# Log decay of two token tiles from one stacked product, gates summed into transposed rows, v centred by projection

### What does this kernel compute?

```python
x = x + xattn(layernorm(x), ctx, ctx)
x = x + ffn(layernorm(x))

def xattn(q, k, v):
    qkv = concatenate([q, k, v], axis=-1)
    ig = qkv @ igate_kernel + igate_bias
    log_f = log_sigmoid(qkv @ fgate_kernel + fgate_bias)
    cs = cumsum(log_f, axis=-1)                              # over the 64 tokens
    log_D = where(tril, cs[:, None] - cs[None, :] + ig[None, :], -inf)
    m = max(log_D, axis=-1)
    C = (q @ k.T / sqrt(16)) * exp(log_D - m)                # per sequence and head, 64x64
    h = C / (maximum(abs(sum(C)), exp(-m)) + 1e-6) @ v
    return (h - mean(h)) * rsqrt(var(h) + 1e-6) * outnorm_weight    # per head

def ffn(x):                                                  # a norm and a mix, then 2 of 8 experts
    n = layer_norm(x, g1, be1); x = x + n + n @ mix_w + mix_b
    n = layer_norm(x, g2, be2)
    combine = top2(softmax(n @ router_w))
    return x + sum_e combine_e * (silu(n @ w1[e] + b1[e]) @ w2[e] + b2[e])
```

### What was edited?

The log decay of a tile comes from the mask's product and one product of two stacked fp32r operands of 128 rows: rows 0 to 63 of one side hold the two parts of a and of the other the head's mask, rows 64 to 127 the selector and the two parts of the top. A stack holds two tiles (`a_side`, `top_side`). The gates are summed by TensorE straight into transposed rows (`to_rows`), the biases come in by a product, and v is centred by a product with `proj`. ScalarE takes over the first two w_hi and three of the four masked copies of q; GpSimd fills the constant halves of the two sides.

```diff
-FILL_WARM, FILL_C, FILL_Q, FILL_GATES, FILL_HEADS, FILL_NORMS, FILL_Z, FILL_ROUTE, FILL_UP = 18, 2, 3, 5, 19, 1, 1, 4, 3
+FILL_WARM, FILL_C, FILL_GATES, FILL_LN, FILL_HEADS, FILL_NORMS, FILL_Z, FILL_ROUTE, FILL_UP = 18, 1, 1, 2, 19, 1, 1, 4, 3
...
+            pool.wait_ge(s["v_h8"], 2)
+            pool.tensor_scalar(a_side[64:128].rearrange("p q a b t -> p q (a b) t"),
+                               m4[64:128, None, :, None].to_broadcast([64, 4, 4, S]), 1.0, None, ALU.mult
+                               ).then_inc(s["c_sides"], 1)
+            pool.wait_ge(s["c_sides"], 1)
+            for q in range(4):
+                pool.tensor_scalar(top_side[0:64, q], h8[0:64, :, None].to_broadcast([64, NH, S]), 1.0, None, ALU.mult
+                                   ).then_inc(s["c_sides"], 1)
+            pool.wait_ge(s["c_sides"], 5)
+            pool.wait_ge(s["c_zero"], 1)
             for b in range(2):
                 pool.memset(v2[64 * b:64 * b + 64, :, :, b, DH:DH + 1], 1.0).then_inc(s["c_v2zero"], 1)
...
+            rsqrt_guess(0, 1, NT)
             for a in range(2):
                 act.wait_ge(s["t_ctx"], 4 * (a + 1))
                 act.activation(c_t[:, 4 * a:4 * a + 4].rearrange("p j b t -> p (j b t)"), ps[:, 2 + a, :],
                                ACT.Copy).then_inc(s["a_ct"], 1)
-                if a == 0:
-                    rsqrt_guess(0, 1, NT)
...
-            act.wait_ge(s["v_absf"], 1)
+            def q_diag(half, h):
+
+                act.wait_ge(s["a_q"], 2)
+                act.wait_ge(s["c_small"], 3)
+                for jp in range(2):
+                    j2 = slice(4 * jp + 2 * half, 4 * jp + 2 * half + 2)
+                    act.activation(qd[:, j2, :, h], q_t[:, j2], ACT.Copy, scale=e2[:, h:h + 1]
+                                   ).then_inc(s["a_qd"], 1)
+
+            def place_v(b):
+
+                rows = slice(64 * b, 64 * b + 64)
+                act.wait_ge(s["t_v"], 2)
+                act.wait_ge(s["c_v2zero"], 2)
+                act.activation(v2[rows, 4:8, :, b, 0:DH], ps[rows, 1, :].rearrange("p (j h d) -> p j h d", h=NH, d=DH),
+                               ACT.Copy).then_inc(s["a_v2b"], 1)
+
+            q_diag(0, 0)
+            act.wait_ge(s["t_gates"], NT)
+            act.activation(absf[:], ps[:, 4, 0:128].rearrange("p (j g) -> p j g", g=16)[:, :, 0:8], ACT.Abs
+                           ).then_inc(s["a_abs"], 1)
+            act.wait_ge(s["a_abs"], 1)
             act.activation(ef[:], absf[:], ACT.Exp, scale=-1.0).then_inc(s["a_exp"], 1)
             act.wait_ge(s["a_exp"], 1)
             act.activation(lnf[:], ef[:], ACT.Ln, bias=1.0).then_inc(s["a_ln"], 1)
-            for b in range(2):
-                rows = slice(64 * b, 64 * b + 64)
-                act.wait_ge(s["v_a"], b + 1)
-                act.activation(a_hi[rows, :], a_blk[rows, b], ACT.Copy).then_inc(s["a_ahi"], 1)
-            act.wait_ge(s["t_cs"], 1)
-            act.wait_ge(s["v_a"], 2)
-            act.wait_ge(s["c_blkzero"], 2)
-            for b in range(2):
-                act.activation(c_blk[64 * b:64 * b + 64, b, :], ps[64 * b:64 * b + 64, 6, 0:64],
-                               ACT.Copy).then_inc(s["a_cblk"], 1)
-
+            place_v(0)
+
+            act.wait_ge(s["t_at"], 1)
+            act.activation(a_parts[0:64].rearrange("p q t -> p (q t)"), ps[0:64, 6, 0:256], ACT.Copy
+                           ).then_inc(s["a_aparts"], 1)
+            act.wait_ge(s["v_alo"], 1)
+            act.wait_ge(s["v_h8"], 2)
+            for a in range(2):
+                for b in range(2):
+                    act.activation(a_side[0:64, :, a, b], a_parts[0:64].bitcast(F32), ACT.Copy,
+                                   scale=m4[0:64, 2 * a + b:2 * a + b + 1]).then_inc(s["a_aside"], 1)
+            place_v(1)
             act.wait_ge(s["t_vecs"], 1)
-            act.activation(vecs_t[:], ps[:, 1, 256:256 + NVEC], ACT.Copy).then_inc(s["a_vecs"], 1)
-            act.wait_ge(s["c_pick"], 1)
-            act.activation(pick_r[:], pick[:], ACT.Copy).then_inc(s["a_id"], 1)
+            act.activation(vecs_t[:], ps[:, 7, 448:448 + NVEC], ACT.Copy).then_inc(s["a_vecs"], 1)
...
+
+            def w_high(slot):
+
+                act.wait_ge(ld_raw[slot], 32)
+                act.activation(w_hi[:, slot, :], raw[:, slot, :], ACT.Copy).then_inc(s["whi"], 1)
...
                 if n == 6:
                     rsqrt_guess(1, 2, 32)
                 decay(n)
-                if n == 0:
+                if n == 1:
 
                     act.wait_ge(s["t_em"], 2)
-                    act.activation(em[:].rearrange("p jh b h -> p b jh h"),
-                                   ps[:, 7, 384:448].rearrange("p (b jh h) -> p b jh h", b=2, h=NH),
-                                   ACT.Exp, scale=-1.0).then_inc(s["a_em"], 1)
+                    act.activation(em[:].rearrange("p jh b h -> p (jh b h)"), ps[:, 7, 384:448], ACT.Exp
+                                   ).then_inc(s["a_em"], 1)
+                if n in (1, 2):
+                    q_diag(1, n - 1)
+                if n in (3, 5):
+                    w_high(n // 2 - 1)
                 if n == 4:
                     squares(0)
...
+            for t in (ig_blk, nl_blk):
+                dve.memset(t[:], 0.0).then_inc(s["c_blkzero"], 1)
+            dve.wait_ge(s["c_ident"], 1)
+            dve.tensor_reduce(h8[:], ident[:].rearrange("p (k h) -> p h k", h=NH), axis=AX.X, op=ALU.add
+                              ).then_inc(s["v_h8"], 1)
+            dve.tensor_reduce(m4[:], ident[:].rearrange("p (k g h) -> p g k h", k=4, g=4), axis=AX.XY, op=ALU.add
+                              ).then_inc(s["v_h8"], 1)
             dve.memset(v2[:], 0.0).then_inc(s["c_zero"], 1)
 
             for j in range(NT):
+                if j == 4:
+                    dve.wait_ge(s["c_small"], 3)
+                    dve.scalar_tensor_tensor(out=proj[:].rearrange("p (h d) -> p h d", d=DH),
+                                             in0=e8[:, :, None].to_broadcast([128, NH, DH]), scalar=-DH ** -0.5,
+                                             in1=ident[:].rearrange("p (h d) -> p h d", d=DH), op0=ALU.mult,
+                                             op1=ALU.add).then_inc(s["v_proj"], 1)
...
-            for a in range(2):
-                dve.wait_ge(ld_ctx[a], 16)
-            dve.tensor_reduce(vsum[:].rearrange("p j h -> p (j h)"), cx.rearrange("p j (h d) -> p (j h) d", d=DH),
-                              axis=AX.X, op=ALU.add).then_inc(s["v_vsum"], 1)
-            dve.wait_ge(s["v_vsum"], 1)
-            dve.tensor_scalar(vmean[:], vsum[:], 1.0 / DH, None, ALU.mult).then_inc(s["v_vmean"], 1)
-
-            def centre_v(b):
-
-                dve.wait_ge(s["v_vmean"], 1)
-                dve.wait_ge(s["c_v2zero"], 2)
+            dve.wait_ge(s["t_v"], 1)
+            dve.wait_ge(s["c_v2zero"], 2)
+            for b in range(2):
                 rows = slice(64 * b, 64 * b + 64)
-                dve.tensor_tensor(v2[rows, :, :, b, 0:DH], cx[rows].rearrange("p j (h d) -> p j h d", d=DH),
-                                  vmean[rows, :, :, None].to_broadcast([64, NT, NH, DH]), ALU.subtract
-                                  ).then_inc(s["v_vsum"], 1)
-
-            centre_v(0)
+                dve.tensor_copy(v2[rows, 0:4, :, b, 0:DH], ps[rows, 5, :].rearrange("p (j h d) -> p j h d", h=NH, d=DH)
+                                ).then_inc(s["v_v2a"], 1)
...
@@ -625,46 +643,59 @@
                     dve.tensor_scalar(qd[:, j2, :, h], q_t[:, j2], e2[:, h:h + 1], None, ALU.mult
                                       ).then_inc(s["v_qd"], 1)
 
-            dve.wait_ge(s["t_gates"], NT)
-            dve.tensor_tensor(gates[:], ps[:, 4, 0:128].rearrange("p (j g) -> p j g", g=16),
-                              gbias[:, None, :].to_broadcast([128, NT, 16]), ALU.add).then_inc(s["v_gates"], 1)
-            dve.wait_ge(s["v_gates"], 1)
-            dve.scalar_tensor_tensor(out=absf[:], in0=gates[:, :, 0:8], scalar=-1.0, in1=gates[:, :, 0:8],
-                                     op0=ALU.mult, op1=ALU.max).then_inc(s["v_absf"], 1)
-            q_diag(0, 0)
-            dve.wait_ge(s["a_ln"], 1)
-            dve.scalar_tensor_tensor(out=logf[:], in0=gates[:, :, 0:8], scalar=0.0, in1=lnf[:], op0=ALU.min,
-                                     op1=ALU.subtract).then_inc(s["v_logf"], 1)
-            dve.wait_ge(s["c_masks"], 3)
-            dve.tensor_reduce(h8[:], head_of_row[:], axis=AX.X, op=ALU.add).then_inc(s["v_h8"], 1)
-            q_diag(0, 1)
-
-            dve.wait_ge(s["t_cs"], 1)
+            dve.wait_ge(s["a_abs"], 1)
+            g = ps[:, 4, 0:128].rearrange("p (j g) -> p j g", g=16)
+            dve.wait_ge(s["c_blkzero"], 2)
             for b in range(2):
                 rows = slice(64 * b, 64 * b + 64)
-                dve.tensor_tensor(a_blk[rows, b].rearrange("p (j h) -> p j h", h=NH), gates[rows, :, 8:16],
```

(203 more changed lines are left out.)

94 lines of the change are left out of this document (42 added, 52 removed).

### Where does the old version spend its time?

How to read it: one execution, slowest core, us unless ns; L and a number is a source line. 1 busy time by engine, 2 the same in 40 slices (tenths; PEclk the granted TensorE clock), 3 DMA queues, 4 the chain that set the end, 5 groups by cost and what they waited for, 6 DMA issues and landing times.

```text
span 161.3 us, 2649 instructions
## 1 busy us (share of the span) xinstructions
PE 148.3 (92%) x927; PEld 109.5 (68%) x927; DVE 121.6 (75%) x267; ACT 95.6 (59%) x132; POOL 32.7 (20%) x42
## 2 busy tenths in 40 slices
PE   7978799998999899699999899899899899999970
PEld 2465567777478567478888688688687688688850
DVE  6869779695988768837667957948958957958791
ACT  4063532341464979975777777767768768668600
POOL 3650005502064000000802302303203205000000
PEclk9999999999999999999999999999999999999998
DMA  4994000440000000001998220310400000000006
GB/s 119 235 221 128 2 4 0 134 130 0 2 0 6 0 0 0 0 0 22 415 415 327 69 65 0 94 40 0 113 17 0 0 0 0 0 0 2 0 0 130
DMA packets 11540, 10.84 MB, mean 67 GB/s; under 512 B 1749, under 2 KB 10242, under 8 KB 11274
## 3 DMA queue, kind: packets, MB, share of 16 engines
q1 hardware_dynamic: 10474, 10.19, 21.9%
q10 hardware_dynamic: 1056, 0.52, 1.2%
HBM read 10.15 MB, written 0.56 MB: 66 GB/s over the span
## 4 chain that ended last, share of the span: by engine, by line
PE 56%; DVE 22%; ACT 11%; issue 7%; DVEq 1%; ACTq 0%
DVE h_lo L866 11%; PE ps L1263 6%; PE ps L1265 6%; PE ps L1264 5%; PE ps L1093 5%; PE ps L1005 4%; PE ps L1012 4%; ACT h_hi L518 4%; PE ps L1186 4%; PE ps L1187 4%; PE ps L1188 4%; DVE part_all L918 2%; PE ps L1074 2%; ACT h_f L514 2%; PE ps L1152 2%
## 5 line engine op out<-in xcount | busy, mean ns | idle before, releaser
L866 DVE TENSOR_TENSOR h_lo<-h_f,h_hi 128x1024 fp32r<-128x1024 f32 x30 | 43.4, 1448 | 13.9 <-ACT h_hi L518 13.9
L514 ACT ACTIVATE h_f<-ps,b_now 128x1024 f32<-128x1024 f32 x30 | 33.6, 1121 | 22.7 <-PE ps L1188 17.4
L360 POOL TENSOR_TENSOR w_lo<-raw,w_hi 128x1024 fp32r<-128x1024 f32 x8 | 20.2, 2528 | 86.2 <-DVE w_hi L688 86.2
L518 ACT ACTIVATE h_hi<-ps,b_now 128x1024 fp32r<-128x1024 f32 x30 | 33.3, 1111 | 0.0
L1263 PE MATMUL ps<-h_hi,w_hi 128*128 128x512 f32 x64 | 26.1, 408 | 2.0 <-DVE h_lo L866 2.0
L1186 PE MATMUL ps<-n_hi,w_hi 128*128 128x512 f32 x64 | 25.5, 398 | 1.4 <-ACT h_hi L518 1.4
L1265 PE MATMUL ps<-h_lo,w_hi 128*128 128x512 f32 x64 | 25.3, 396 | 0.0
L1187 PE MATMUL ps<-n_hi,w_lo 128*128 128x512 f32 x64 | 25.2, 394 | 0.0
L1264 PE MATMUL ps<-h_hi,w_lo 128*128 128x512 f32 x64 | 25.2, 393 | 0.0
L1188 PE MATMUL ps<-n_lo,w_hi 128*128 128x512 f32 x64 | 25.0, 390 | 0.0
L1263 PEld LDWEIGHTS ps<-h_hi,w_hi 128*128 128x128 f32 x64 | 12.0, 188 | 6.9 <-DVE h_lo L866 4.1
(11 more groups left out here) (188 smaller groups left out, 194.6 us busy)
## 6 DMA issues: line engine op xcount, KB each, us to landing
raw<-in_L_ffn_w SPq DMA_DIRECT2D x16, 256.0 KB, 3.1
comb_all<-comb_dram SPq DMA_DIRECT2D x1, 3072.0 KB, 12.3
comb_all<-comb_dram SPq DMA_DIRECT2D x1, 1024.0 KB, 5.3
comb_all<-in_ctx ACTq DMA_DIRECT2D x2, 256.0 KB, 5.2
comb_all<-in_x SPq DMA_DIRECT2D x2, 256.0 KB, 4.4
x<-in_x SPq DMA_DIRECT2D x2, 256.0 KB, 5.6
out<-y SPq DMA_DIRECT2D x4, 128.0 KB, 2.5
onw<-n_L_xattn_outnorm_weight SPq DMA_DIRECT2D x1, 64.0 KB, 3.6
```

Source lines behind the costliest of these rows:

```text
L360: pool.tensor_tensor(w_lo[:, slot, :], raw[:, slot, :], w_hi[:, slot, :].bitcast(F32), ALU.subtract).then_inc(s["p_wlo"], 1)
L514: act.activation(h_f[:, g % 2, :], src, ACT.Silu, bias=bias)
L518: act.activation(h_hi[:, g % 4, :], src, ACT.Silu, bias=bias).then_inc(s["a_hi"], 1)
L866: dve.tensor_tensor(h_lo[:, g % 4, :], h_f[:, g % 2, :], h_hi[:, g % 4, :].bitcast(F32), ALU.subtract).then_inc(s["v_lo"], 1)
```

### How fast was the old version?

| what | value |
|---|---|
| median of 3 runs | 162.27 us (162.02 to 162.95) |
| the profiled execution's own time, its span | 163.01 us, 161.3 us |
| granted TensorE clock, mean | 0.997 |
| TensorE busy in the span | 148.3 us (92%) |
| VectorE, ScalarE, GpSimd busy | 121.6, 95.6, 32.7 us |
| busy from 20 to 40 us: TensorE, VectorE, ScalarE, GpSimd | 19.58, 15.68, 6.08, 5.99 us |
| busy from 40 to 56 us: TensorE, VectorE, ScalarE, GpSimd | 15.54, 13.59, 9.71, 4.70 us |

### What was predicted before the run?

TensorE was taken to bound the kernel from about 20 to 40 us. Log decays saving 5.4 us, less 2 given back in the loop, plus 0.7 gained ahead, made 4.1 us: 158.2 us, range 156.3 to 160.8.

### What happened to the run time?

Change in run time: +3.9%.

The changed kernel takes 168.66 us (median of 4 runs, 167.72 to 169.74), the kernel before 162.2 us beside it. The ratio is 1.0392, with a 95% interval of 1.031 to 1.0474: clearly slower. The profiled execution took 169.34 us, with a span of 167.5 us against 161.3.

A forecast was written before the change was run, and what follows sets the result against it.

The forecast's parts named there:

- A tile's log decay costs 0.68 us less, 5.4 us over eight.: TensorE's tile loop: two of five products remain, 0.64 us a tile instead of 1.32.
- Two us are given back in the loop.: Tile loop: VectorE becomes the limit in places and w_hi copies stand between ScalarE exponentials, costing 2 us.
- 0.7 us gained ahead of the loop.: Before the loop: gates ready about 1 us sooner, partly eaten by small products and ScalarE copies; 0.7 us net.
- the far case: GpSimd's constant fills at 4 ns a column: v2, gates and first exponential some 6 us late, end near 164 us.
- The strongest way to the other side, near 164 us, by late fills.: GpSimd fills 3,072 columns before v2's ones, delaying gates some 6 us; slower by over 0.5% had chance 0.07.
- What follows the loop is unchanged, so the shift reaches the end.: From the second half's norm on: untouched chain and experts, so starting about 4.1 us earlier ends 4.1 us earlier.

The follow-up runs named there:

- the three edits: Changed kernel with v2's ones ahead of GpSimd's fills, unread products in TensorE's two 0.6 us gaps, and earlier w_hi copies: 167.69 us, ratio 1.0249.

### Why was the prediction wrong?

The forecast was 158.2 us, with 156.3 to 160.8 as the range; the kernel took 168.66, against 162.2 before. The main cause is TensorE's clock. After gaps in TensorE's work it was at 1.2 GHz from 24.0 to 37.6 us, which is 13.6 of the 21.6 us of the loop over the tiles. The stretch from the first products with v to the sixth log decay took 13.3 us, against 8.2 for the same products in a kernel where the clock stayed up: 5.1 us. It was low again from 44.4 to 47.8 us, for about 1.1 us more. The second cause is a hold: VectorE's small instructions take some 2 us beside GpSimd's subtraction `w_lo`, and TensorE then stands. The two are tied, as the hold opens gaps behind which the clock falls. None of the edits got back to the kernel before: with products that nobody reads put into the three gaps ahead of the loop the ratio to the kernel before went from 1.039 to 1.025, with `w_lo` moved away from the norm of the first heads to 1.019, and with both and the ones of v2 moved ahead to 1.025, though the loop then held 2.4 GHz up to 33.5 us. Only when the two `w_lo` subtractions were left out as well did two executions of four come out under it. The split into microseconds compares traces stretch by stretch and is no measurement of one cause at a time.

- **"A tile's log decay costs 0.68 us less, 5.4 us over eight."** The size was right at 2.4 GHz: with the clock kept up, a tile takes 1.60 us and not 2.38, which is 0.78 less. The step that failed is the silent one, that TensorE would keep that clock. I never looked at what holds it up. The clock fell after gaps of 1.46, 0.60 and 0.62 us that TensorE had ahead of the loop. With products that nobody reads put into them the loop ran at 2.4 GHz up to 41.7 us; with only the longest gap taken away it still fell, at 23.6 us. The kernel before, with five such products left out and so one gap of 1.62 us there, fell too, at 15.1 us, and took 164.29 against 162.47 us. So the products that nobody reads, which the change cut from ten to four between the first transposes and the log decay, carried time. Whether they do it by closing gaps or by being wide, no run separates. The Trainium skill, "TensorE: Matmul & The Clock Gate", section "HAM oscillation — how this bites in real kernels", tells of such a loss in a loop that waits for a DMA between its pieces and so starts each piece cold. The traces here agree in kind only, with the low level behind gaps and 2.82 against 1.60 us a tile: the waits are for other engines, and one fall lasts over several tiles.

- **"Two us are given back in the loop."** Where neither clock nor hold disturbs it, about right: with the clock kept up and no `w_lo` in it, the loop takes 14.9 us against 18.0 before, 3.1 us less. Six of the eight log decays lie in it, 4.7 us at 0.78 each, so 1.6 were given back. What the step left out is GpSimd's `w_lo`, which holds VectorE. Moving w_hi to ScalarE put the second `w_lo` (2.35 us) under the norm of the first heads, and a VectorE product of 32 columns took 2.06 us in place of 0.18, ending 0.05 us after it. TensorE stood for 2.57 us, and its clock fell again. Gap and fall cost 1.6 and 1.1 us. The row was there to be seen before: a copy of four columns took 1.96 us beside a `w_lo` in the old kernel. I took it for idle time. It was idle time there: with the two subtractions left out, the kernel before took 162.81 us, ratio 0.9997. The Trainium skill, "SBUF — State Buffer", section "Who interferes with whom", says that a VectorE instruction with two inputs in SBUF contends with a GpSimd one that reads SBUF, over ports that the two engines share, and that one with at most one such input, outside the two-port modes, does not. The traces agree: `rs_t` and `hv` (the latter with the gaps filled) have two such inputs and took 2.06 and 2.34 us beside `w_lo`, while `cmat`, with one input in PSUM, took 0.69 us when it ran wholly beside a `w_lo`, with the three edits together.

- **"0.7 us gained ahead of the loop."** Wrong way: 1.8 us lost. The loop started at 24.01 us and not at 22.25 (21.71 in the old kernel with its subtractions left out, so this start moves by half a microsecond from profile to profile), although two of the eight log decays lie ahead of it and were counted as a gain. GpSimd's fills of 3,072 columns took 8.8 us, 2.9 ns a column, and the ones of v2 stood behind them; with the ones ahead, the start came back by 1.1 us, to 22.9. I had priced this path only as the far case, at 4 ns a column and 6 us, and put it at nothing in the sum. The other 0.7 us (1.2 against the start at 21.71) remain in every version. The first exponential comes no earlier (20.80 us with the ones ahead, 20.71 before), as ScalarE has the four copies of the a side and a copy of v ahead of it, and the eight small products of the running top with the two beside them take 1.6 us ahead of the first values, where two products took 0.3.

- **The strongest way to the other side, near 164 us, by late fills.** It came in part, 1.1 us, but the larger part was the clock, which the forecast named nowhere. With 88% on faster, it was far too sure.

- **What follows the loop is unchanged, so the shift reaches the end.** Right for the shift: with the clock kept up and `w_lo` left out, the values ended 2.5 us earlier than before and the span was 2.5 us shorter; against the old kernel with `w_lo` left out both are 1.9. In the change as it is, the second half's norm started 5.1 us later (45.65 against 40.54), and the 19 products behind the loop, at the low clock for part of their time, added 1.1 of the 6.2 us by which the span grew.

Without both costs, and with the low parts of two experts' weights left out, the changed kernel took 160.7 us in two of four executions, against a median of 162.73 beside it, which is 1.2% faster and not the 2.5% of the forecast; the other two took 163.5 and 163.7. With all its work, no version got under the kernel before. When `w_lo` was moved behind the loop, it held VectorE for 4.6 us there, and the kernel took 166.03 us.

### What carries over to other kernels?

When a change takes work from TensorE, look at the gaps that it opens, not at the busy time it saves: with less to do TensorE waits more. Here its clock was at half for 7 to 24 us behind one gap of 1.6 us, or two of 0.6, though not behind every such gap: two of 0.49 and 0.69 us inside the loop, 2.8 us apart, left it up. Before an engine's work is moved in time, list what runs beside it on the others. A long GpSimd operation next to a tiny VectorE one that takes ten times its usual time is a hold, even where it costs nothing yet. Edits that each mend a fault may have to be made together, since each alone only moves the wait: three edits that should have brought the ratio under 1 brought it from 1.039 to 1.025.

### What did the runs show of the hardware that was not expected?

- Two gaps of 0.59 and 0.62 us, with some products between, were followed by a fall to 1.2 GHz about 2.9 us behind the second (gaps between 19.0 and 20.7 us, fall at 23.6, with the ones moved ahead). The distance differs: the change as it is fell 2.2 us behind its last gap, the kernel before with five products left out just as its gap of 1.62 us ended, and the kernel with the three edits 0.6 us ahead of the end of its gap of 3.08 us. Gaps of 0.49 and 0.69 us, ending at 28.26 and 31.77 us, were followed by no fall in the kernel without w_lo.
- How long the clock stays down differs widely for the same loop: 13.6 us in the change as it is, 24 us with the ones moved ahead or with w_hi earlier, though TensorE had no gap over 0.34 us meanwhile. In these last two, and with the three edits, it rose only in the products of 512 columns that nobody reads, behind the loop; in the change as it is it rose within the loop, at 37.6 us.
- GpSimd's plain copy with a multiplication, its input repeated along the columns, took 2.9 ns a column on 64 partitions (2,950 ns for 1024, 1,490 for 512), more than its subtraction of two full operands on 128 (2,350 ns for 1024).
